# A four-layer sequence kernel: the lag of the second layer's attention goes from 12 to 14 heads, and its key masks are made one step later

## The chip, the cores and the metric

The kernel runs on one core of a Trainium2 chip. The metric is the device time of one execution in microseconds. The core has five engines with a queue of instructions each: TensorE (PE; its weight loads are shown as PEld), VectorE (DVE), ScalarE (ACT), GpSimd (POOL) and SyncE (SP), which here starts the DMAs. Each queue is worked off in its own order; between queues the program sets semaphores by hand.

## What is computed

Four layers run one after the other over x (4 x 256 x 128, handled as 1024 tokens of width 128), each steered by one condition vector per batch: an attention block with an MLP, a second attention block with rotary positions, a recurrent block with quantised weights, and a linear attention. Only the second layer (index 1) matters here. It has 16 heads of width 8 on 4 batches of 256 tokens, so 64 pairs of batch and head, numbered n = 16 x batch + head and called heads below:

```python
nx = _ada_rmsnorm(x, time_emb, w_norm1, t1_w1, t1_b1, t1_w2, t1_b2)
q = (nx @ wq + bq).reshape(b, s, N_HEADS, HEAD_DIM)
...
q = q * c + _rotate_half(q) * si
k = k * c + _rotate_half(k) * si
scores = jnp.einsum('bshd,bthd->bhst', q, k) / jnp.sqrt(jnp.float32(HEAD_DIM))
probs = jax.nn.softmax(scores, axis=-1)
attn = jnp.einsum('bhst,bthd->bshd', probs, v).reshape(b, s, D_MODEL)
x = x + attn @ wo + bo
```

## The kernel before

Everything is held in SBUF. The second layer's attention is one loop of STEPS = 86 steps, `for i in range(STEPS)`, written out once in each engine's block; a step has no barrier, so the engines are held together by semaphores alone. What an engine does in step i is a software pipeline over heads:

- TensorE: `scores1(i)` (L1097) makes the scores of head i with queries on the partitions: two matmuls on line L1107, into bank i % 2. `scores_less_max(i - LAG)` (L1119) makes the scores of an earlier head again, with keys on the partitions, and subtracts the row maxima by a second product: four matmuls, L1127 and L1128 in turn, into bank 2 + n % 2. Every fourth step `values1` (L1132) multiplies four heads' exponentials by the values (16 small matmuls, L1140). Once per 16 steps it makes the next batch's QKV product (`qkv1`, L1084), transposes its parts (`turn_part`, L1093), transposes the outputs (`turn_values`, L1150), and every eighth step the maxima of eight heads (`turn_max`, L1116).
- VectorE: `top1(i)` (L1706) takes the row maxima of head i from the first scores; it also does the rotary step and the low parts of the next batch.
- ScalarE, in this order in a step: `take_max` (a copy of the transposed maxima into mT, every eighth step), `exponents1(i - LAG)` (the exponential, L705, into pT1), early masks, `take_values` (a copy of the values' result into oT), `high_parts`, `take_part` (a copy of a transposed part of the next batch into kaT or qaT), `mask_key(i + 2)`, and `weave`, the row work of the third layer's condition, with a Silu in step 26. All of ScalarE's activations are recorded on the helper line L532 and are told apart by the tiles they write: the exponentials write `big` or `tab_` from a bank, the masks `kaM` from `kaT`, the values copies `area` from a bank, the maxima `mT`.

`mask_key(n)` (L644) copies the 32 rows of head n's key out of kaT into slot n % 16 of kaM, whose other rows are zero, so that a full-height matmul reads one head. It waits until `scores_less_max(n - 16)` has read the slot (a1_ST) and until the batch's keys are there (a1_taken). For the first batch the masks are made earlier, ahead of the loop and in steps up to 11. `scores1(n)` waits for `mask_key(n)` (a1_kM), for the maxima two heads back (a1_max) and for all four parts of the batch (a1_taken).

The places of the values and the outputs in the loop are counted from LAG: VALUES = LAG + 5, VALUES_TAKE = LAG + 6, OUT_TURN = LAG + 19, OUT_TAKE = LAG + 20. The maxima of eight heads have their own fixed places, 8, 9 and 10 steps behind the first of the eight. Banks 5 and 6 are shared by turns between maxima, QKV products, parts and outputs, in the order in which the loop comes to them (`shared_uses`, L348), and each use waits for the one two before it.

Of the kernel before, what the change touches and what calls it, by code (L numbers as in the profile page):

```python
# [35 lines left out]
H = 16  # L36
# [44 lines left out]
def cond_seq_kernel(nc, x, w0, w1, w2, wa2, w3, col, row, adr, tab, out):  # L81
    ctx = ExitStack()
    with ctx:
        sems = {}

        def S(name):

            if name not in sems:
                sems[name] = ctx.enter_context(nc.semaphore(name))
            return sems[name]  # L90
# [192 lines left out]
        USE, TOP, WORTH, SCALE, CLIP, TURN, TAKE, PRODUCT, RESULT = 2, 3, 4, 5, 6, 7, 8, 9, 10  # L283
        NH = NB * H

        LAG = 12
        STEPS = NH + 22
        MAX_PARTS, MAX_TURN, MAX_TAKE = 8, 9, 10
        VALUES, VALUES_TAKE, OUT_TURN, OUT_TAKE = LAG + 5, LAG + 6, LAG + 19, LAG + 20
        ATT_TURN, ATT_TAKE, ATT_OUT, ATT_ADD = 52, 53, 54, 56  # L290
# [37 lines left out]
        def octet(i, offset):  # L328

            return at_step(i, offset, 8, NH // 8)  # L330

        def quad(i, offset):

            return at_step(i, offset, 4, NH // 4)
# [7 lines left out]
        def of_batch(i, steps):  # L342

            b, j = i // H + 1, i % H
            return [len(steps) * b + n for n, at in enumerate(steps) if at == j and b < NB]
# [33 lines left out]
        def masked_key(n):  # L379

            r = head_rows(n)
            return kaM[r, n % H, :], kaT[r, n % H // 4, n // H % 2 * SEQ:(n // H % 2 + 1) * SEQ]
# [147 lines left out]
        def _(act):  # L530
            def acti(o, i, f, **kw):
                return nc.scalar.activation(o, i, f, **kw)  # L532
# [102 lines left out]
            def high_parts(m):  # L635

                b, i = m // 2, 1 - m % 2
                act.wait_ge(S("a1_rope"), QT * (b + 1))
                if b >= 1:
                    act.wait_ge(S("a1_part"), 4 * (b - 1) + 2 * (m % 2 + 1))  # L640
                acti(hi_of(i), rope_of(i, b).unsqueeze(2).to_broadcast([P, QT * H, 2, DH1]), ACT.Copy
                     ).then_inc(S("a1_hi"), 1)

            def mask_key(n):  # L644

                if n < 4:
                    act.wait_ge(S("kaM_zero"), 1)
                if n >= H:
                    act.wait_ge(S("a1_ST"), n - H + 1)
                act.wait_ge(S("a1_taken"), 4 * (n // H) + 2)  # L650
                dst, src = masked_key(n)
                acti(dst, src, ACT.Copy).then_inc(S("a1_kM"), 1)

            def take_part(n):
                act.wait_ge(S("a1_part"), n + 1)
                if n >= 8:
                    act.wait_ge(S("a1_kM" if n % 4 < 2 else "a1_ST"), H * (n // 4 - 1))
                acti(part_place(n), bank[shared_bank("part", n)][:, :].rearrange("p (g t) -> p g t", g=2), ACT.Copy
                     ).then_inc(S("a1_taken"), 1)
# [20 lines left out]
            def weave(i):  # L680
                if i == WEAVE["wa2"] - 1:
                    act.wait_ge(S("ada_piece"), ada_pieces("wa2"))
                    acti(a4[0][:, 0:ADA], a4[2][:, 0:ADA], ACT.Silu).then_inc(S("silu_row"), 1)
                for name in ADA_NAMES:
                    s = i - WEAVE[name]
                    if s == 0 and name == "wa0":
                        act.wait_ge(S("silu_row"), 1)
                        ada_square(name)
                    if s == 0 and name in ("wa1", "wa3"):
                        act.wait_ge(S("ada_piece"), ada_pieces(name))  # L690
                        ada_square(name)
                    if s == 0 and name in ("wa2", "wa4"):
                        act.wait_ge(S("ada_src"), {"wa2": 1, "wa4": 3}[name])
                        ada_square(name)
                    for p in at_step(s, RESULT, 2, len(splits(ADA_SHAPE[name][2]))):
                        ada_result(name, p)
                if i == WEAVE["wr"]:
                    act.wait_ge(S("ada_src"), 2)
                    ada_square("wr")

            def exponents1(n):
                act.wait_ge(S("a1_ST"), n + 1)
                if n >= 6:
                    act.wait_ge(S("a1_PV"), (n - 6) // 4 + 1)
                acti(pT1[n % 6], bank[2 + n % 2][:, :], ACT.Exp).then_inc(S("a1_exp"), 1)  # L705

            def take_max(o):
                act.wait_ge(S("a1_mT"), o + 1)
                acti(mT[:, o % 2, :], bank[shared_bank("max", o)][:, 0:SEQ], ACT.Copy).then_inc(S("a1_mTs"), 1)

            def take_values(g):
                act.wait_ge(S("a1_PV"), g + 1)
                if g >= 4:
                    act.wait_ge(S("a1_oT"), QT * (g // 4))
                acti(oT[:, g % 4, :], bank[4][:, 0:SEQ], ACT.Copy).then_inc(S("a1_o"), 1)

            def take_outputs(half):
                act.wait_ge(S("a1_aTmm"), half + 1)
                acti(aT1[half], bank[shared_bank("att", half)][:, :], ACT.Copy).then_inc(S("a1_aT"), 1)
# [5 lines left out]
            for i in range(4):  # L725
                mask_key(i)
            for i in range(STEPS):
                for o in octet(i, MAX_TAKE):
                    take_max(o)
                if 0 <= i - LAG < NH:  # L730
                    exponents1(i - LAG)
                if i + 4 < H:
                    mask_key(i + 4)
                for g in quad(i, VALUES_TAKE):
                    take_values(g)
                for m in of_batch(i, HIGH_STEP):
                    high_parts(m)
                for n in of_batch(i - 1, PART_STEP):
                    take_part(n)
                if H <= i + 2 < NH:  # L740
                    mask_key(i + 2)
                if i == ATT_TAKE:
                    take_outputs(0)
                weave(i)
# [143 lines left out]
        def _(pe):  # L888
# [208 lines left out]
            def scores1(n):  # L1097

                g, at = n % H // 4, n // H % 2 * SEQ
                pe.wait_ge(S("a1_taken"), 4 * (n // H) + 4)  # L1100
                pe.wait_ge(S("a1_kM"), n + 1)
                if n < 2:
                    pe.wait_ge(S("x_ready"), 2)
                else:
                    pe.wait_ge(S("a1_max"), n - 1)
                for q in range(QT):
                    m = mm(bank[n % 2][:, q * SEQ:(q + 1) * SEQ], qaT[:, g, at + q * P:at + (q + 1) * P],  # L1107
                           kaM[:, n % H, :], start=True, stop=True)
                m.then_inc(S("a1_S"), 1)
# [9 lines left out]
            def scores_less_max(n):  # L1119

                g, at = n % H // 4, n // H % 2 * SEQ
                pe.wait_ge(S("a1_mTs"), n // 8 + 1)
                if n >= 2:
                    pe.wait_ge(S("a1_exp"), n - 1)
                for k in range(QT):
                    to = bank[2 + n % 2][:, k * SEQ:(k + 1) * SEQ]
                    mm(to, kaM[:, n % H, k * P:(k + 1) * P], qaT[:, g, at:at + SEQ], start=True, stop=False)  # L1127
                    m = mm(to, msel[:, n % 8:n % 8 + 1].to_broadcast([P, P]), mT[:, n // 8 % 2, :],  # L1128
                           start=False, stop=True)
                m.then_inc(S("a1_ST"), 1)  # L1130
# [75 lines left out]
            for i in range(STEPS):  # L1206
                for o in octet(i, MAX_TURN):
                    turn_max(o)
                if i < NH:
                    scores1(i)  # L1210
                if 0 <= i - LAG < NH:
                    scores_less_max(i - LAG)
                for t in of_batch(i, QKV_STEP):
                    qkv1(t)
                for n in of_batch(i, PART_STEP):
                    turn_part(n)
                for g in quad(i, VALUES):
                    values1(g)
                for n in out_tile(i, OUT_TURN):
                    turn_values(n)  # L1220
                if i == ATT_TURN:
                    turn_outputs(0)
                if i == ATT_OUT:
                    outputs(0)
                weave(i)
# [869 lines left out]
```

## Time and profile before

| | us |
|---|---|
| median of 3 runs (535.45 to 535.69) | 535.58 |
| the profiled execution | 535.45 |
| its span in the profile | 533.7 |
| the loop, first scores to last values matmuls | 239.6 to 364 |
| TensorE busy over the span | 393.5 (74%) |
| VectorE busy | 367.3 (69%) |
| ScalarE busy | 293.7 (55%) |
| GpSimd busy | 129.9 (24%) |

The span is what lies between the first and last instruction; the 1.75 us beside it belong to the execution and are left as they are. No engine is busy all the time. The page's busy shares are means over stages with different limits, so for a change in one loop the stretch of that loop is to be read: who waits for whom there, and how far apart its steps are. The rows for that stand two sections below.

### The profile page before, as it was taken

To read this page: it belongs to the slowest core of one execution; us is meant where nothing else is said; L and a number is where in the kernel's file an instruction comes from. 1 tells how busy PE (TensorE), PEld (TensorE's weight loads), DVE (VectorE), ACT (ScalarE), POOL (GpSimd) and SP (SyncE) were. 2 spreads that over 40 slices of the span, in tenths; PEclk is the share of its full clock that TensorE was granted. 3 is DMA by queue.
4 is the path that set the end of the run, shared out by engine and by line. 5 is a ranking of instruction groups with operands and counts; after the bars stand their busy time and mean duration, and the time that the engine had idled before them with its cause. 6 is when DMAs were issued, how large, how long until landed. Compare 5 with 4: busy or idle time off the path is not lost.

```text
span 533.7 us, 7608 instructions
## 1 busy us (share of the span) xinstructions
PE 393.5 (74%) x2464; PEld 272.9 (51%) x2465; DVE 367.3 (69%) x937; ACT 293.7 (55%) x817; POOL 129.9 (24%) x125
## 2 busy tenths in 40 slices
PE   5989999999988799646886888898991531155564
PEld 5656576576555486434764566665461421004353
DVE  4478779779899852629774775822269459889794
ACT  1565565874673515355788688865521851275352
POOL 1000000000000037600764581400933022272101
PEclk9999999999999988856898999998797555555597
DMA  8940000000000000000000000000000000000001
GB/s 318 445 159 1 1 1 2 1 1 1 1 1 1 1 0 2 0 0 1 0 1 2 1 1 2 1 1 2 1 0 0 1 0 1 0 0 2 0 0 41
DMA packets 3838, 13.29 MB, mean 25 GB/s; under 512 B 372, under 2 KB 2420, under 8 KB 3284
## 3 DMA queue, kind: packets, MB, share of 16 engines
q1 hardware_dynamic: 3800, 12.81, 6.1%
q8 instruction: 21, 0.34, 0.3%
q14 instruction: 17, 0.14, 0.1%
HBM read 12.28 MB, written 0.52 MB: 24 GB/s over the span
## 4 chain that ended last, share of the span: by engine, by line
PE 53%; DVE 23%; ACT 13%; issue 8%; POOL 1%; DMA 1%; POOLq 0%; SPq 0%; ACTq 0%; DVEq 0%
PE bank L937 6%; ACT big L532 5%; PE bank L957 4%; PE bank L985 4%; PE bank L971 4%; DVE area L1405 3%; ACT area L532 3%; PE bank L1140 3%; DVE area L1408 3%; PE bank L1107 3%; PE bank L999 3%; PE bank L942 3%; DVE tab_ L1405 2%; PE bank L1056 2%; PE bank L1259 2%
## 5 line engine op out<-in xcount | busy, mean ns | idle before, releaser
L532 ACT ACTIVATE big<-bank,nmax 128x256 f32<-128x256 f32 x128 | 59.2, 473 | 29.8 <-DVE nmax L1557 16.3
L532 ACT ACTIVATE area<-bank 128x512 f32<-128x512 f32 (+4 forms) x84 | 43.2, 518 | 56.0 <-PE bank L942 16.2
L532 ACT ACTIVATE big<-bank 128x512 f32<-128x512 f32 (+1 forms) x84 | 43.0, 516 | 39.1 <-PE bank L985 15.1
L1706 DVE TENSOR_REDUCE nmax<-bank 128x2 f32<-128x512 f32 x64 | 43.7, 686 | 30.1 <-PE bank L1107 29.9
L1565 DVE COPY area<-bank 128x512 f32<-128x512 f32 x64 | 42.4, 684 | 10.2 <-PE bank L971 10.2
L448 POOL TENSOR_TENSOR rstd<-rstd,halves 128x2 f32<-128x2 f32 x4 | 2.8, 698 | 182.9 <-DVE rstd L1408 182.9
L1107 PE MATMUL bank<-kaM,qaT 128*128 128x256 f32 x128 | 33.6, 352 | 16.9 <-ACT kaT L532 5.2
L971 PE MATMUL bank<-tabs,big 128*128 128x128 f32 x256 | 37.6, 278 | 7.9 <-DVE big L1408 7.9
L971 PEld LDWEIGHTS bank<-tabs,big 128*128 128x128 f32 x256 | 29.8, 140 | 23.6 <-DVE big L1408 14.2
L1557 DVE TENSOR_REDUCE nmax<-bank 128x2 f32<-128x512 f32 x64 | 41.6, 683 | 0.4 <-PE bank L957 0.4
L1408 DVE TENSOR_SCALAR big<-big,rrec 128x256 f32<-128x256 f32 x128 | 36.5, 349 | 1.1
L937 PE MATMUL bank<-xT,w0s 128*128 128x256 f32 x128 | 33.9, 396 | 4.1 <-issue 4.1
L957 PE MATMUL bank<-area 64*128 64x256 f32 x256 | 36.3, 402 | 0.0
L1107 PEld LDWEIGHTS bank<-kaM,qaT 128*128 128x128 f32 x128 | 21.5, 211 | 28.1 <-issue 18.1
L985 PE MATMUL bank<-area 128*64 128x256 f32 x256 | 34.7, 392 | 0.6 <-ACT big L532 0.6
L1127 PE MATMUL bank<-qaT,kaM 128*128 128x256 f32 x128 | 34.0, 289 | 0.9 <-ACT big L532 0.5
L1274 PE MATMUL bank<-identb,area 128*128 128x128 bf16 x40 | 6.0, 309 | 38.1 <-DVE area L1408 38.0
L1128 PE MATMUL bank<-mT,msel 128*128 128x256 f32 x128 | 33.1, 282 | 0.0
L483 POOL TENSOR_SCALAR w2s<-w2s 128x768 f32<-128x768 f32 (+4 forms) x15 | 32.5, 2164 | 1.2
L957 PEld LDWEIGHTS bank<-area 64*128 64x128 f32 x256 | 22.0, 186 | 13.8 <-issue 12.0
L937 PEld LDWEIGHTS bank<-xT,w0s 128*128 128x128 f32 x128 | 22.3, 189 | 12.6 <-issue 10.6
L532 ACT ACTIVATE kaM<-kaT 32x256 fp32r<-32x256 f32 x64 | 26.4, 413 | 1.4
(226 smaller groups left out, 913.6 us busy)
## 6 DMA issues: line engine op xcount, KB each, us to landing
w2s<-w SPq DMA_DIRECT2D x1, 4352.0 KB, 26.6
rows<-row SPq DMA_DIRECT2D x1, 1600.0 KB, 10.9
w0s<-w SPq DMA_DIRECT2D x3, 512.0 KB, 6.9
w1s<-w SPq DMA_DIRECT2D x1, 1408.0 KB, 15.8
w0s<-w SPq DMA_DIRECT2D x1, 1024.0 KB, 12.9
xs<-x SPq DMA_DIRECT2D x1, 512.0 KB, 4.3
out<-tab_ SPq DMA_DIRECT2D x2, 256.0 KB, 2.3
tabs<-tab SPq DMA_DIRECT2D x1, 425.5 KB, 5.3
```

The source lines that it names most:

```text
L532: return nc.scalar.activation(o, i, f, **kw)
L937: m = mm(to[:, cc * SEQ:(cc + 1) * SEQ], part(w0s, W0, "qkv", at, at + P), rhs, start=True, stop=True)
L957: m = mm(bank[(2 * p + a) % 4][:, q * SEQ:(q + 1) * SEQ], qT[r, b % 2, c, q * P:(q + 1) * P], kT[r, b % 2, c, :], start=True, stop=True)
L971: m = nc.tensor.transpose(bank[4 + n % 2][:, k * SEQ + q * P:k * SEQ + (q + 1) * P], prob[:, n % 4, q, k * P:(k + 1) * P], ident)
L985: m = mm(bank[6][a * DH0:(a + 1) * DH0, 0:SEQ], vs[:, b % 2, k, (2 * c + a) * DH0:(2 * c + a + 1) * DH0], pT[:, n % 4, k, :], start=(k == ...
L1107: m = mm(bank[n % 2][:, q * SEQ:(q + 1) * SEQ], qaT[:, g, at + q * P:at + (q + 1) * P], kaM[:, n % H, :], start=True, stop=True)
L1127: mm(to, kaM[:, n % H, k * P:(k + 1) * P], qaT[:, g, at:at + SEQ], start=True, stop=False)
L1128: m = mm(to, msel[:, n % 8:n % 8 + 1].to_broadcast([P, P]), mT[:, n // 8 % 2, :], start=False, stop=True)
L1408: return V.tensor_scalar(o, a, s1, s2, op0, op1) if s2 is not None else V.tensor_scalar(o, a, s1, None, op0)
L1557: V.tensor_reduce(nmax0[:, n % 4, :], bank[n % 4][:, :].rearrange("p (q k) -> p q k", q=QT), AX, ALU.max, negate=True).then_inc(S("a0_max" ...
L1565: V.tensor_copy(pT[:, n % 4].rearrange("p k q -> p (k q)"), bank[4 + n % 2][:, :]).then_inc(S("a0_pT"), 1)
L1706: V.tensor_reduce(nmax[:, n // 8, :, n % 8], bank[n % 2][:, :].rearrange("p (q k) -> p q k", q=QT), AX, ALU.max, negate=True).then_inc(S(" ...
```

## The change

LAG becomes 14. `mask_key` is called for head i + 1 in step i instead of head i + 2, and waits for all four parts of its batch instead of two. `scores1` no longer waits for the parts itself. Everything that counts from LAG (values, outputs) moves two steps back with it; STEPS stays 86.

```diff
-        LAG = 12
+        LAG = 14
...
-                act.wait_ge(S("a1_taken"), 4 * (n // H) + 2)
+                act.wait_ge(S("a1_taken"), 4 * (n // H) + 4)
...
-                if H <= i + 2 < NH:
-                    mask_key(i + 2)
+                if H <= i + 1 < NH:
+                    mask_key(i + 1)
...
                 g, at = n % H // 4, n // H % 2 * SEQ
-                pe.wait_ge(S("a1_taken"), 4 * (n // H) + 4)
                 pe.wait_ge(S("a1_kM"), n + 1)
```

ScalarE's queue at the end of the first batch, steps 12 to 17: `big` and `tab_` from bank2 or bank3 are the exponentials of heads 0, 1, 2 and so on, `qaT` the part copies, `kaM` the masks of heads 16, 17 and on. Before:

```order
L532 ACTIVATE big<-bank2 128x512 [waits a1_ST]
L532 ACTIVATE big<-bank3 128x512 [waits a1_ST]
L532 ACTIVATE big<-bank2 128x512 [waits a1_ST]
L532 ACTIVATE qaT<-bank5 128x2x256 [waits a1_part]
L532 ACTIVATE kaM<-kaT 32x256 [waits a1_taken,a1_ST]
L532 ACTIVATE big<-bank3 128x512 [waits a1_ST]
L532 ACTIVATE qaT<-bank6 128x2x256 [waits a1_part]
L532 ACTIVATE kaM<-kaT 32x256 [waits a1_taken,a1_ST]
```

And after the change:

```order
L532 ACTIVATE big<-bank2 128x512 [waits a1_ST]
L532 ACTIVATE qaT<-bank5 128x2x256 [waits a1_part]
L532 ACTIVATE big<-bank3 128x512 [waits a1_ST]
L532 ACTIVATE qaT<-bank6 128x2x256 [waits a1_part]
L532 ACTIVATE kaM<-kaT 32x256 [waits a1_taken,a1_ST]
L532 ACTIVATE big<-bank2 128x512 [waits a1_ST]
L532 ACTIVATE kaM<-kaT 32x256 [waits a1_taken,a1_ST]
```

The first mask stood behind the exponentials of heads 0 to 2 and one part copy; it stands now behind those of heads 0 and 1 and both part copies. From there on each step has one exponential and one mask, as before.

TensorE's queue in step 33, around the first output transposes (L1150 before, L1149 after, since one line is gone; `nmx` are the maxima, `w1s,xT` the QKV product). Before, steps 32 and 33:

```order
L1150 MATMUL bank6<-tabs,area 128x128 [waits a1_taken,a1_o]
L1150 MATMUL bank6<-tabs,area 128x128 x3
L1116 MATMUL bank5<-tabs,nmx 128x128 [waits a1_norm,a1_nm]
L1116 MATMUL bank5<-tabs,nmx 128x128
L1107 MATMUL bank1<-kaM,qaT 128x256 [waits a1_max,a1_kM,a1_taken]
```

After the change, step 33 and the start of step 34:

```order
L1115 MATMUL bank5<-tabs,nmx 128x128 [waits a1_taken,a1_nm]
L1115 MATMUL bank5<-tabs,nmx 128x128
L1106 MATMUL bank1<-kaM,qaT 128x256 [waits a1_max,a1_kM]
L1106 MATMUL bank1<-kaM,qaT 128x256
L1126 MATMUL bank3<-qaT,kaM 128x256 [waits a1_exp,a1_mTs]
L1127 MATMUL bank3<-mT,msel 128x256
L1126 MATMUL bank3<-qaT,kaM 128x256
L1127 MATMUL bank3<-mT,msel 128x256
L1084 MATMUL bank6<-w1s,xT 128x384 [waits a1_taken,xT]
L1149 MATMUL bank5<-tabs,area 128x128 [waits a1_mTs,a1_o]
L1149 MATMUL bank5<-tabs,area 128x128 x3
L1106 MATMUL bank0<-kaM,qaT 128x256 [waits a1_max,a1_kM]
```

The output transposes moved from ahead of the maxima to behind them, and the first of them waits now for ScalarE's copy of the maxima (a1_mTs) instead of a part copy.

## Rows read from the trace of the kernel before

**Rows 1.** Table of stretches of the loop: length, busy per engine (count), granted clock, DMA
```profile
261.90:294.40 32.50, 24.60 (x193) 18.03 (x193) 20.87 (x45) 25.94 (x53) 20.09 (x12) 0.95 0.01 2
294.40:323.20 28.80, 24.12 (x207) 18.20 (x207) 21.95 (x50) 21.29 (x48) 19.34 (x12) 1.00 0.00 1
323.20:346.40 23.20, 20.32 (x182) 15.67 (x182) 17.43 (x33) 19.32 (x42) 5.70 (x10) 1.00 0.01 2
```

**Rows 2.** Timeline of PE: start, duration, instruction [idle before <- releaser]
```profile
294.38 0.50 PE L1107 MATMUL bank<-kaM,qaT 128*128 128x256 f32 x2 [0.68 <-ACT qaT L532]
294.72 0.28 PE L1127 MATMUL bank<-qaT,kaM 128*128 128x256 f32 x1
...
295.07 0.28 PE L1128 MATMUL bank<-mT,msel 128*128 128x256 f32 x1
...
342.24 0.47 PE L1107 MATMUL bank<-kaM,qaT 128*128 128x256 f32 x2 [0.66 <-ACT kaM L532]
```

**Rows 3.** Timeline of ACT, the same two places
```profile
295.39 0.60 ACT L532 ACTIVATE big<-bank 128x512 f32<-128x512 f32 x1 [0.62 <-PE bank L1128]
296.01 0.41 ACT L532 ACTIVATE kaM<-kaT 32x256 fp32r<-32x256 f32 x1
...
341.73 0.41 ACT L532 ACTIVATE kaM<-kaT 32x256 fp32r<-32x256 f32 x1
```

**Rows 4.** Timeline of PE: scores of heads 16, 48 and 63
```profile
261.92 0.50 PE L1107 MATMUL bank<-kaM,qaT 128*128 128x256 f32 x2 [1.27 <-ACT qaT L532]
...
323.18 0.51 PE L1107 MATMUL bank<-kaM,qaT 128*128 128x256 f32 x2 [0.42 <-ACT qaT L532]
...
346.39 0.50 PE L1107 MATMUL bank<-kaM,qaT 128*128 128x256 f32 x2
```

**Rows 5.** Timeline of ACT: other copies between exponential and mask
```profile
293.28 0.57 ACT L532 ACTIVATE big<-bank 128x512 f32<-128x512 f32 x1
...
294.35 0.42 ACT L532 ACTIVATE kaM<-kaT 32x256 fp32r<-32x256 f32 x1
...
298.45 0.39 ACT L532 ACTIVATE mT<-bank 128x256 fp32r<-128x256 f32 x1
...
328.35 0.60 ACT L532 ACTIVATE big<-bank 128x512 f32<-128x512 f32 x1 [0.60 <-PE bank L1128]
...
329.25 0.41 ACT L532 ACTIVATE kaM<-kaT 32x256 fp32r<-32x256 f32 x1
```

**Rows 6.** Timeline of ACT: the Silu block in step 26
```profile
281.33 0.40 ACT L532 ACTIVATE kaM<-kaT 32x256 fp32r<-32x256 f32 x1
281.74 1.28 ACT L532 ACT_TABLE_LOAD   x1
...
285.03 0.60 ACT L532 ACTIVATE big<-bank 128x512 f32<-128x512 f32 x1
```

**Rows 7.** Timeline of PE: QKV product, values of four heads, output transposes
```profile
263.67 0.81 PE L1084 MATMUL bank<-w1s,xT 128*128 128x384 f32 x2
264.41 1.07 PE L1140 MATMUL bank<-big,area 128*32 128x256 f32 x16
...
324.00 0.60 PE L1150 MATMUL bank<-tabs,area 128*128 128x128 f32 x4
```

**Rows 8.** Table of stretches, columns as in rows 1: busy time and clock
```profile
246.00:252.00 6.00, 2.93 (x10) 2.09 (x10) 5.83 (x19) 1.87 (x4) 0.00 (x0) 0.50 0.01 3
...
282.00:288.00 6.00, 2.11 (x13) 1.94 (x13) 2.04 (x3) 5.89 (x10) 0.48 (x2) 0.92 0.00 0
...
516.00:522.00 6.00, 2.97 (x20) 2.35 (x20) 4.52 (x19) 3.31 (x5) 1.27 (x2) 1.00 0.00 0
```

**Rows 9.** Timeline of PE: one matmul right after the long idle time
```profile
287.37 0.41 PE L1127 MATMUL bank<-qaT,kaM 128*128 128x256 f32 x1
```

**Rows 10.** Timeline of PE behind head 63: transposed scores of heads 55 and 63
```profile
353.29 0.39 PE L1127 MATMUL bank<-qaT,kaM 128*128 128x256 f32 x1
...
360.94 0.28 PE L1127 MATMUL bank<-qaT,kaM 128*128 128x256 f32 x1
```

## The prediction

> **What bounds the kernel now.** I read the page first: no engine is busy more than 74% of the span, and the diff touches only the second layer's attention loop. So I went to the table of stretches for that loop [rows 1]. Between the first score matmul of head 16 and the last one of head 63, no engine is near full: in 294.40 to 323.20 TensorE is busy 24.12 of 28.80 us, ScalarE 21.29, VectorE 21.95, at full clock. A loop whose engines all have air in them is held by waits, so the order of the queues decides, and the next view is the timeline of one step.
>
> One step i on TensorE is two matmuls of scores for head i (L1107), then four for head i-12 (L1127, L1128). The score matmuls start at 294.38, the first of the four at 294.72, the last at 295.07 [rows 2]. ScalarE's exponential of that head starts at 295.39 and the next key mask at 296.01, 0.41 long [rows 3]. Where TensorE is waiting for such a mask, it starts 0.10 after the mask's end: the mask begun at 341.73 ends at 342.14, the scores start at 342.24 [rows 2, 3]. One trip scores, transposed scores, exponential, mask, next scores is therefore 1.01 + 0.62 + 0.41 + 0.10 = **2.14 us**.
>
> Before the change this trip is spread over two steps: the mask of head n follows, on ScalarE, the exponential of head n-14, whose matmuls are in TensorE's step n-2. So it forces no more than 1.07 us per step. The real pace is 84.47 us for 47 steps (scores of head 16 at 261.92, of head 63 at 346.39 [rows 4]), 1.80 us each, and 1.55 in the last 15.
>
> **The change, part by part.** (1) LAG 12 to 14 moves exponential, transposed scores, values and outputs two steps later against the scores. (2) The mask moves from step i+2 to i+1. (3) TensorE's wait for the fourth part of a batch goes, ScalarE's mask waits for all four instead.
>
> Part 3 by itself costs nothing and gives little. In the new order the fourth part copy stands ahead of that mask on ScalarE anyway, so the stricter wait is met on arrival. What it removed shows as TensorE's idle time before the first scores of batches 1, 2 and 3: 1.27, 0.68 and 0.42 us [rows 2, 4], 2.4 together. They don't vanish: the copy and now the mask behind it still have to come first.
>
> Parts 1 and 2 together are the cost. The mask of head n now follows the exponential of head n-15, whose matmuls (lag 14) are in TensorE's step n-1. TensorE's step n begins with the scores of head n, which need that mask. Both queues run in order, so **the whole 2.14 us trip now lies between one step and the next**. The looser lag does not help, since the exponential stands ahead of the mask in the same queue; what is queued behind the waiting ScalarE is the very mask that TensorE waits for. The two steps of reserve that LAG gives to the transposed maximum (L1116 to L1128) buy nothing, as the loop has no idle time put down to it.
>
> The sum from head 16 to head 63:
> - 47 trips of 2.14: 100.6 us.
> - Values copies stand between exponential and mask: 328.35 to 329.25 is 0.90 against 0.62 [rows 5], 0.28 more; 11 of them fall here: 3.1.
> - Part copies likewise: 293.28 to 294.35 is 1.07, 0.45 more [rows 5]. There are 8, and 4 high-part copies of the same width, priced the same: 12 times 0.45 is 5.4. Their bounds are nothing (if ScalarE's overlap hides them) and 0.6 each.
> - The Silu block in ScalarE's step 26: the mask before it ends at 281.74, the next exponential starts at 285.03 [rows 6], 3.29 us. Of that 0.10 + 1.01 = 1.11 is the trip's own TensorE half, so 2.2 is added. Before, it hit harder (one piece of idle TensorE), which is in the 84.47.
> - TensorE's other work after the four matmuls is covered while ScalarE works: from the last of them (0.69 into the trip) to the next scores is 1.45 us, and the values take 1.0 [rows 7]. With a QKV product ahead (263.67 to 264.41, 0.74) it is 0.12 + 0.74 + 1.00 = 1.86, so 0.4 over, in steps 19 and 35: 0.8.
> - In step 33 the output transposes now wait for a bank that ScalarE's copy of the maximum frees one step later, after the trip's mask: 0.39 [rows 5] + 0.60 [rows 7] + 0.1 = 1.1, once.
> - The idle time at the Silu block probably drops TensorE's clock, as now: in 282 to 288 and after it [rows 8]. A matmul then takes 0.41 instead of 0.28 [rows 2, 9], and their distance grows from about 0.12 to 0.21, near 0.5 us a trip by estimate (four distances and one end). Two trips: 1.0; the bounds are 0 and the rival below.
>
> That is 114.2 against 84.47, **+29.7 us**.
>
> What lies outside. Up to head 16 I put nothing: steps 12 and 13 lose their four matmuls, but scores there are paced by VectorE's maxima; the first exponential now comes with its matmuls about 258.9, then copy, exponential, copy, mask (0.5 + 0.6 + 0.5 + 0.4 and small gaps) bring the scores of head 16 to about 261.9, as before. Bounds: 0.5 either way. Behind head 63, 14 transposed scores are left instead of 12; two heads late in that tail are 0.96 apart (353.29 to 360.94 for 8 of them [rows 10]), so +1.9. All later stages, the DMAs, GpSimd's and SyncE's queues keep their order and slide. GpSimd's weight rounding has slack in a longer loop.
>
> 535.45 (this execution; the median is 535.58) + 29.7 + 1.9 = **567.1 us**. With no surcharge but the Silu block it would be 100.6 + 2.2 + 1.9 - 84.5 = +20.2, 555.7.
>
> **Rivals.**
> A: the trip as above, but TensorE falls to 1.2 GHz for long. For it: with 2.3 us per step it is busy little more than half the time, and in 246 to 252 it stood at half clock with 2.93 of 6 us busy; the Silu block opens a gap near 3 us. Against: in 516 to 522 it held full clock at 2.97 of 6 [rows 8]. From head 28 on, 35 trips at 0.5 are 17.5 more, less the 1.0 in the sum: 583.6; for all 47 it is 589.6. The Trainium skill (TensorE: Matmul & The Clock Gate, section "What's actually happening") says that the throttled clock is the default and that activity releases it; by that alone this rival would be the forecast. The rows at equal busy time go both ways, so I leave it a rival.
>
> B: the change does what it seems to be for, faster. If the masks are always ready a step early, only the three idle pieces count and 535.45 - 2.4 = 533.1. The point that decides is a pace above 2.14 us per step: then the trip fits inside a step. The measured pace is 1.80, 1.55 where no batch is prepared, so it doesn't fit. It would need an exponential that does not wait for its own step.
>
> C: nothing moves (535.5): steps bounded by something else that I have not seen, so that two steps of reserve were never used. Against: with TensorE at 88% or less and the others lower in the stretches [rows 1], a loop that has no other bound must pay the trip.
>
> D: the trip is partly shorter than 2.14, by 0.3 say, because a wait of a different kind is inside my rows: 47 times 0.3 is 14 less, 553.
>
> **How the numbers follow.** Forecast 0.75 (557 to 574), A 0.14, D 0.05, B 0.03, C 0.03. The predicted time is the forecast's. The range 555 to 584 takes in the forecast whole, its bound without surcharges and A's case from head 28 on. Faster by over 0.2% (about what a measurement of this kernel can tell from no change) 0.03, within 0.03, slower 0.94.
>
> **What would show it.** Right: in the new timeline the scores of neighbouring heads 49 to 60 start about 2.1 to 2.4 apart; TensorE's idle time before the score matmuls is put down to ScalarE's kaM copy in nearly every step, and ScalarE's before each exponential to the L1127-type matmuls; scores of head 63 near 376; the tail behind them about 2 longer; stages behind unchanged in length. Wrong: a pace near 1.8 (B, C), a granted clock of 0.5 in long stretches of the loop (A), or a first loop half that already starts late.

## The result, and the profile after

The changed kernel takes **575.44 us** (median), against 535.63 before: 1.071 times as long, 95% interval 1.064 to 1.077. Forecast were 567.1 us and a range of 555 to 584. The profiled execution took 575.39 us, its span is 573.6, 39.9 more than before. Executions of one kernel differ here by up to 18 us, the long ones at a lower mean granted clock, so ratios of totals use undisturbed executions alone, and what the order of the queues costs is read from the loop's own timeline.

The table of stretches of the changed kernel, columns as in rows 1 (the clock is the third number from the end, 1.00 for full); the second stretch begins at the first scores of head 16, the last one at those of head 63:

```profile
238.60:260.50 21.90, 14.81 (x65) 11.40 (x65) 18.16 (x49) 13.53 (x31) 5.10 (x6) 0.70 0.00 1
260.50:292.40 31.90, 20.88 (x140) 14.52 (x140) 16.13 (x32) 20.12 (x39) 14.10 (x8) 0.89 0.00 1
292.40:323.20 30.80, 21.66 (x136) 16.29 (x137) 15.03 (x39) 14.68 (x33) 12.88 (x10) 0.78 0.00 1
323.20:344.30 21.10, 14.46 (x97) 10.10 (x96) 10.62 (x21) 11.40 (x24) 12.63 (x7) 0.83 0.00 1
344.30:381.40 37.10, 25.48 (x192) 18.72 (x192) 19.32 (x36) 21.92 (x46) 5.48 (x10) 0.91 0.00 1
381.40:401.00 19.60, 18.10 (x145) 11.99 (x146) 3.65 (x11) 9.55 (x19) 0.00 (x0) 0.91 0.00 1
```

ScalarE and VectorE do the same work as before in far more time (in 344.30 to 381.40 ScalarE is busy 21.92 of 37.10 us), and the granted clock of the loop is no longer 0.95 to 1.00 as in rows 1, but between 0.78 and 0.91.

Two plain trips in the changed kernel's timeline of TensorE, which answer to rows 2 (L1106 is the old L1107, L1126 and L1127 the old L1127 and L1128):

```profile
366.55 0.51 PE L1106 MATMUL bank<-kaM,qaT 128*128 128x256 f32 x2 [1.18 <-ACT kaM L532]
366.89 0.29 PE L1126 MATMUL bank<-qaT,kaM 128*128 128x256 f32 x1
...
367.25 0.28 PE L1127 MATMUL bank<-mT,msel 128*128 128x256 f32 x1
368.65 0.51 PE L1106 MATMUL bank<-kaM,qaT 128*128 128x256 f32 x2 [1.12 <-ACT kaM L532]
...
370.73 0.50 PE L1106 MATMUL bank<-kaM,qaT 128*128 128x256 f32 x2 [1.12 <-ACT kaM L532]
```

And ScalarE's timeline between them, which answers to rows 3:

```profile
367.56 0.60 ACT L532 ACTIVATE big<-bank 128x512 f32<-128x512 f32 x1 [1.06 <-PE bank L1127]
368.18 0.41 ACT L532 ACTIVATE kaM<-kaT 32x256 fp32r<-32x256 f32 x1
...
369.65 0.60 ACT L532 ACTIVATE big<-bank 128x512 f32<-128x512 f32 x1 [0.64 <-PE bank L1127]
370.27 0.41 ACT L532 ACTIVATE kaM<-kaT 32x256 fp32r<-32x256 f32 x1
```

The two engines take turns. Scores at 366.55, exponential at 367.56, mask at 368.18, next scores at 368.65: each waits for the other in every step, and a plain trip is 2.10 and 2.08 us. The list of waits from 238 to 410 us, the whole attention loop of the changed kernel, says the same in sum (us in total, times, longest):

```profile
DVE nmax L1705 <- PE bank L1106: 68.5, 49, 6.9
PEld bank L1106 <- ACT kaM L532: 54.4, 47, 3.2
PE bank L1106 <- ACT kaM L532: 41.3, 39, 2.8
ACT big L532 <- PE bank L1127: 40.8, 37, 2.0
...
ACT tab_ L532 <- PE bank L1127: 20.9, 18, 2.2
```

In the kernel before, from 238 to 366 us, the line for the same wait was:

```profile
PE bank L1107 <- ACT kaM L532: 3.5, 2, 2.8
```

Between the scores of heads 16 and 63 alone, 38.1 of TensorE's 38.5 idle us in the changed kernel are such waits for a mask. (Part of DVE's 68.5 us falls ahead of head 16, where VectorE waited in the kernel before too.)

Where the 39.9 us lie, from the starts of the first scores, heads 16 and 63, and the last values matmuls:

| | before | after | difference |
|---|---|---|---|
| ahead of the loop | 239.58 | 238.61 | -1.0 |
| head 0 to 16 | 22.34 | 21.85 | -0.5 |
| head 16 to 63 | 84.47 | 120.96 | +36.5 |
| head 63 to the last values | 16.17 | 21.08 | +4.9 |
| behind them | 171.14 | 171.10 | 0.0 |

### The profile page after: what moved, and what is told of

It reads as the page before. It is cut to its first block, busy times and chain, and to the rows that moved or that the text cites. A ratio compares the mean times of both kernels' runs of the same rounds, so it can differ in the third digit from the quotient of the medians.

```text
span 573.6 us, 7608 instructions
## 1 busy us (share of the span) xinstructions
PE 407.5 (71%) x2464; PEld 279.7 (49%) x2465; DVE 367.2 (64%) x937; ACT 295.3 (51%) x817; POOL 129.5 (23%) x125
## 4 chain that ended last, share of the span: by engine, by line
PE 52%; DVE 22%; ACT 13%; issue 9%; POOL 1%; DMA 1%; POOLq 0%; ACTq 0%; SPq 0%; DVEq 0%
PE bank L937 6%; PE bank L1106 5%; ACT big L532 4%; PE bank L985 4%; PE bank L957 4%; PE bank L971 4%; PE bank L1126 3%; ACT kaM L532 3%; PE bank L1127 3%; DVE area L1404 3%; PE bank L999 3%; PE bank L1139 3%; ACT area L532 3%; PE bank L942 2%; DVE area L1407 2%
## 5 line engine op out<-in xcount | busy, mean ns | idle before, releaser
L1705 DVE TENSOR_REDUCE nmax<-bank 128x2 f32<-128x512 f32 x64 | 44.0, 690 | 68.6 <-PE bank L1106 68.5
L532 ACT ACTIVATE area<-bank 128x512 f32<-128x512 f32 (+4 forms) x84 | 43.2, 517 | 56.0 <-PE bank L942 16.2
L1106 PE MATMUL bank<-kaM,qaT 128*128 128x256 f32 x128 | 37.5, 385 | 45.3 <-ACT kaM L532 41.3
L1106 PEld LDWEIGHTS bank<-kaM,qaT 128*128 128x128 f32 x128 | 23.5, 231 | 62.4 <-ACT kaM L532 54.4
L1126 PE MATMUL bank<-qaT,kaM 128*128 128x256 f32 x128 | 38.0, 316 | 0.7 <-ACT big L532 0.3
L1407 DVE TENSOR_SCALAR big<-big,rrec 128x256 f32<-128x256 f32 x128 | 36.5, 349 | 1.1
L1127 PE MATMUL bank<-mT,msel 128*128 128x256 f32 x128 | 37.0, 308 | 0.0
L1273 PE MATMUL bank<-identb,area 128*128 128x128 bf16 x40 | 5.9, 308 | 38.1 <-DVE area L1407 38.0
L1126 PEld LDWEIGHTS bank<-qaT,kaM 128*128 128x128 f32 x128 | 27.7, 216 | 3.8 <-issue 3.8
```

Of the source, the lines that this page charges most:

```text
L1407: return V.tensor_scalar(o, a, s1, s2, op0, op1) if s2 is not None else V.tensor_scalar(o, a, s1, None, op0)
L1705: V.tensor_reduce(nmax[:, n // 8, :, n % 8], bank[n % 2][:, :].rearrange("p (q k) -> p q k", q=QT), AX, ALU.max, negate=True).then_inc(S(" ...
```

## Experiments

The theory going in: the price is that a mask stands behind an exponential whose matmuls are in the step just before. Rivals: the lag itself; the mask copy's own time; and, for what exceeds the forecast, the clock. All loops below are from the first scores of head 16 to those of head 63, each in one profiled execution.

### The lag alone

```diff
-        LAG = 12
+        LAG = 14
```

> The kernel before with LAG = 14 alone; masks stay at head i + 2 in step i, all waits as before. Theory (the cost is the mask behind the exponential whose matmuls are in the step just before; two steps of distance are kept here): the trip still has two steps, so the pace from head 16 to 63 stays near 1.8 us (84 to 87 us in all), the tail is two heads longer (+1.9): 535 to 540 us. Rival (the lag itself costs, by bank order and a later values stage): 555 us or more, with waits on banks 5 and 6.

Measured: 80.90 us for the loop, less than the 84.47 before, and 19.5 for the tail. The stretches (loop, tail) of that kernel:

```profile
260.30:341.20 80.90, 67.56 (x563) 52.07 (x563) 60.43 (x128) 66.30 (x141) 45.52 (x34) 0.98 0.01 1
341.20:362.00 20.80, 18.12 (x166) 11.95 (x164) 3.74 (x12) 11.07 (x23) 0.00 (x0) 1.00 0.00 1
```

Its profiled execution took 528.77 us, the other three 541 to 547 at lower clocks, so its total decides nothing (before on that chip: 531.76 median). The rival falls: the lag doesn't cost in the loop, it gives 3.6 us there and takes 3.3 back in the tail. The expectation missed the gain: it had 84 to 87 us for the loop, and 1.9 more for the tail.

### The mask's place alone

```diff
-        LAG = 14
+        LAG = 12
```

(against the changed kernel)

> The changed kernel with LAG back at 12: masks at head i + 1, the wait for all parts on ScalarE, none on TensorE. Theory: the trip of 2.1 us lies between neighbouring steps just as in the changed kernel, so heads 16 to 63 take 118 to 123 us, the tail is as before: 571 to 575 us. Rival (lag is the cost): 533 to 540 us.

Measured: 586.21 us, 1.101 times the kernel before (1.091 to 1.111). The mask's place alone gives the whole loss and more. The size missed: 129.2 us for the loop, not 118 to 123, and with it the total, expected at 571 to 575. Its stretches:

```profile
260.90:390.00 129.10, 88.60 (x579) 62.94 (x579) 59.31 (x128) 68.39 (x142) 43.55 (x33) 0.80 0.00 1
390.00:408.00 18.00, 15.79 (x142) 10.66 (x143) 3.55 (x11) 10.15 (x23) 0.00 (x0) 1.00 0.00 1
```

At a mean clock of 0.80 against 0.86 in the changed kernel, the clock was the suspect.

### The mask ahead of the exponential, in the same step

```diff
+                if H <= i + 1 < NH and (i + 1) % H:
+                    mask_key(i + 1)
                 if 0 <= i - LAG < NH:
                     exponents1(i - LAG)
...
-                if H <= i + 1 < NH:
+                if H <= i + 1 < NH and (i + 1) % H == 0:
                     mask_key(i + 1)
```

(against the changed kernel: LAG 14, masks still for head i + 1)

> The changed kernel, with the mask of head i + 1 put ahead of the exponential on ScalarE in the same step (except the first head of a batch, whose parts come later in that step). LAG 14, same masks, same copies, same count. Theory: the exponential is no longer between its matmuls and the next mask, so the trip closes over two steps again; heads 16 to 63 take 84 to 90 us, in all 534 to 542 us. Rival (the mask in step i + 1 is too late whatever stands ahead of it, or the mask copy itself is the price): above 555 us.

Measured: 535.64 us, 1.006 times the kernel before (1.002 to 1.010); the loop takes 80.74 us, below the 84 to 90 expected and as short as with the lag alone. Swapping two neighbours in one queue takes back nearly the whole loss. The mask in step i + 1 is not too late as such, nor is its copy the price: what stood ahead of it was. TensorE's time waiting for kaM in that loop (38.1 us on the PE line in the changed kernel):

```profile
PEld bank L1108 <- ACT kaM L532: 15.4, 18, 2.7
PE bank L1108 <- ACT kaM L532: 10.2, 11, 2.5
```

### The changed kernel with TensorE kept busy

```diff
                 weave(i)
+                if 20 <= i < NH and i % 4 != 3:
+                    pe.wait_ge(S("a1_o"), (i - 20) // 4 + 1)
+                    for _ in range(10 if i % 4 else 6):
+                        mm(bank[4][:, 256:384], identb[:, :], identb[:, :], start=True, stop=True)
```

> The changed kernel with small extra matmuls into an unused part of bank 4 at the end of three of four steps from 20 on (10, 10 and 6 of 128 columns), in time in which TensorE waits for ScalarE anyway. They change nothing that is computed. Theory with a clock share (about 7 us of the loop come from stretches at 1.2 GHz): the granted clock of the loop goes from 0.85 to 0.95 or more and the total falls by 4 to 8 us, to 567 to 571. Rival (the clock share is small, or the low clock is not due to TensorE's idle time): within 1.5 us of the changed kernel, or slower by the filler.

The loop and the tail:

```profile
263.80:377.90 114.10, 87.50 (x850) 68.06 (x850) 59.91 (x127) 68.13 (x141) 42.61 (x33) 0.99 0.00 1
377.90:399.00 21.10, 18.13 (x165) 11.95 (x165) 3.64 (x11) 11.38 (x24) 0.00 (x0) 1.00 0.00 1
```

With 286 matmuls more, the loop is 6.9 us shorter: 114.10 instead of 120.96, at a granted clock of 0.99 instead of 0.86. The total didn't show it as forecast (573.29 median; 565.87 to 574.54; 1.071 times the kernel before, interval 1.058 to 1.084, the same ratio as the changed kernel's): in the profiled execution the stages behind the loop took 175.3 us instead of 171.1, the first 16 heads 1.5 more, and what lies ahead of them 1.9 more. So the expectation holds for the loop and misses for the total.

### The mask's place alone, with TensorE kept busy

The same extra matmuls in the kernel with LAG 12 and masks at i + 1, two steps earlier in the pattern of four:

```diff
-        LAG = 14
+        LAG = 12
...
+                if 18 <= i < NH and i % 4 != 1:
+                    pe.wait_ge(S("a1_o"), (i - 18) // 4 + 1)
+                    for _ in range(10 if i % 4 != 2 else 6):
+                        mm(bank[4][:, 256:384], identb[:, :], identb[:, :], start=True, stop=True)
```

> The kernel with LAG 12 and masks at head i + 1 (measured at 586 us, heads 16 to 63 in 129.2 us at a mean clock of 0.80), with the same small extra matmuls that held the clock up in the changed kernel. Theory (the order of the queues costs about 30 us, all beyond is the clock): heads 16 to 63 take 113 to 116 us at a clock of 0.95 or more, as with LAG 14, and the tail behind head 63 is 16 us as before. Rival (LAG 12 with late masks has a longer trip of its own): 120 us or more at full clock.

```profile
261.20:376.40 115.20, 91.58 (x872) 70.01 (x872) 58.77 (x128) 68.42 (x142) 43.22 (x33) 0.97 0.01 1
376.40:393.20 16.80, 15.14 (x140) 10.66 (x141) 3.55 (x11) 9.50 (x19) 0.00 (x0) 1.00 0.00 1
```

129.2 us became 115.2, 562.5 in all (one execution). So with the clock up, the loop takes 114 to 115 us at either lag: the order's price is near 30 us, and what the two kernels have beyond it, 7 and 14 us, goes with the clock. The split is good to about 1 us, since the extra matmuls lengthen a step here and there: step 34 takes 3.36 us with them and 2.82 without.

### A second copy between exponential and mask

```diff
+                if n >= H:
+                    if n >= H + 4:
+                        act.wait_ge(S("spare"), n - H - 3)
+                    acti(area[head_rows(n), 13640 + n % 4 * SEQ:13640 + (n % 4 + 1) * SEQ], src, ACT.Copy
+                         ).then_inc(S("spare"), 1)
                 acti(dst, src, ACT.Copy).then_inc(S("a1_kM"), 1)
```

(against the changed kernel with the extra matmuls)

> The changed kernel with the extra matmuls, and from head 16 on each mask is preceded by a second copy of the same rows into a spare place, 0.41 us of ScalarE per step. ScalarE is busy only 68 of 114 us there. Theory (ScalarE's whole time between the exponential and the mask lies in every trip): heads 16 to 63 take 47 x 0.42 = 20 us more, 132 to 136. Rival (ScalarE has air, and the copy goes into it): 114 to 119.

Measured: 131.54 us for the loop, 17.4 more, just under the 132 to 136 expected; the step between plain heads is 2.39 instead of 2.09. That makes 14.1 of the 17.4; most of the rest lies in the first four steps, ahead of the extra matmuls, which took 12.47 us at a mean clock of 0.59 instead of 8.83 at 1.00. ScalarE's timeline shows why it is 0.30 and not 0.41: the mask starts 0.32 after the copy ahead of it.

```profile
373.51 0.60 ACT L532 ACTIVATE tab_<-bank 128x512 f32<-128x512 f32 x1 [1.06 <-PE bank L1132]
374.13 0.42 ACT L532 ACTIVATE area<-kaT 32x256 f32<-32x256 f32 x1
374.45 0.40 ACT L532 ACTIVATE kaM<-kaT 32x256 fp32r<-32x256 f32 x1
```

ScalarE was busy only 60% of that loop and yet passed the added copy's 0.30 us on to every plain step. That is the trip's signature; outside such a trip the idle 40% would have taken the copy in.

### The waits alone

```diff
-                act.wait_ge(S("a1_taken"), 4 * (n // H) + 2)
+                act.wait_ge(S("a1_taken"), 4 * (n // H) + 4)
...
-                if H <= i + 2 < NH:
+                if H <= i + 1 < NH and (i + 1) % H == 0:
+                    mask_key(i + 1)
+                if H <= i + 2 < NH and (i + 2) % H:
                     mask_key(i + 2)
...
-                pe.wait_ge(S("a1_taken"), 4 * (n // H) + 4)
```

(against the kernel before)

> The kernel before with part 3 of the change alone: ScalarE's masks wait for all four parts, TensorE's scores for none, and only the first mask of a batch moves from step 16b - 2 to 16b - 1, where the fourth part has been copied. Theory: nothing, within 0.5% of the kernel before; heads 16 to 63 in 83 to 87 us. Rival (the removed wait was worth its idle time): 2 us or more faster.

Measured: 0.9997 times the kernel before (0.995 to 1.004), loop 84.02 us. The removed wait was worth nothing; it is met as a wait for kaM instead (1.68 us ahead of the scores of head 16, where the kernel before waited 1.27 for qaT).

### Towards a faster kernel

The theory says to lengthen the distance rather than shorten it. In the kernel before, the mask of head i + 2 was put ahead of the exponential:

```diff
+                if H <= i + 2 < NH:
+                    mask_key(i + 2)
                 if 0 <= i - LAG < NH:
                     exponents1(i - LAG)
...
-                if H <= i + 2 < NH:
-                    mask_key(i + 2)
```

> The kernel before (LAG 12, masks at head i + 2) with the mask put ahead of the exponential on ScalarE. Theory: the trip then closes over three steps instead of two, the long idle time behind the Silu block and the waits at the batch starts shrink; heads 16 to 63 in 79 to 83 us, 530 to 534 us in all on a chip where the kernel before takes 532 to 536. Rival (two steps of distance were already enough): no difference beyond 0.3%.

Loop 81.66 us, 2.8 less than before; total 0.986 times (0.978 to 0.994). The same kernel once more, and one with masks for head i + 3:

> The same kernel as the one with the mask of head i + 2 ahead of the exponential at LAG 12, which measured 1.4% faster than the kernel before (interval 0.6 to 2.2%). Theory: the gain is real and about 0.5 to 1% (in the traces the loop itself is 2.8 us of 535 shorter, the rest is a stage behind it that runs at another clock); 530 to 533 us against 534 to 536 before. Rival: the gain was luck of the clock behind the loop, and here it is under 0.3%.

> The same, with the mask made for head i + 3 in step i, still ahead of the exponential: the trip closes over four steps. Theory (three steps of distance already cover the Silu block and the batch starts as far as masks can): within 0.3% of the kernel with head i + 2. Rival (masks are still late somewhere): heads 16 to 63 another 2 us or more shorter than 81.7.

The repeat has its loop at 81.82 us, but totals of 526.85 to 540.11 (median 537.62, the kernel before 536.54), too far apart for a ratio; with head i + 3 the loop is 81.43 and the ratio 0.998 (0.993 to 1.002). So the loop is shorter by 2.7 to 3.0 us in three profiles, a further step of distance adds nothing to speak of, and whether the whole kernel gains is not settled: the stages behind the loop vary by more than the gain. The lowest single executions point that way, 527.28 and 526.85 us against 530.48 and 530.50 for the kernel before on the same chips, but they are picked out, not compared as groups.

## Why the prediction was right, and where it missed

- **The trip between neighbouring steps.** Right, and shown from three sides: alone it gives the loss, swapped with the exponential it is gone, lengthened by a copy it grows. Its length was forecast at 2.14 us from rows 2 and 3 and is 2.08 to 2.10 (the scores start 0.06 us after the mask's end, not 0.10); over 47 trips that is about 2 us too much. Of the signs named ahead, neighbouring heads from 49 to 59 start 1.95 to 2.38 apart, and the two steps behind them, with the clock down, take 3.02 and 2.80. The scores of head 63 came at 381.4, not near 376.
- **The surcharges on the trip.** The sum was 114.2 us, 1.0 of it for the clock; with the clock held up the loop took 114.10. Term by term, as steps of the kernel with extra matmuls (from the scores of one head to those of the next): with a values copy 2.37 against 2.09 (0.28, as forecast), with a part copy 2.60 and a high-part copy 2.61 (0.5 each, forecast 0.45), with QKV product and values 2.55 (0.46, forecast 0.4), the Silu step with its part copy 4.68 (2.1 for the Silu, forecast 2.2), the output transposes 3.58 (1.5, forecast 1.1). Step 34 was not in the sum: the second output transposes wait for VectorE to clear the QKV bank (0.94 us of idle TensorE in the changed kernel), and the step takes 2.82 there instead of 2.09. These misses and the trip's 2 us cancel, so the sum is as close to 114.10 as it is partly by luck.
- **The clock in the loop.** This is the term that was mis-sized: 1.0 us forecast, 6.9 found. The clock was expected to fall once, at the Silu block, for two trips. It fell again and again:

```profile
260.00:264.00 4.00, 2.63 (x14) 2.40 (x15) 1.69 (x5) 1.42 (x3) 3.83 (x4) 0.76 0.00 0
...
320.00:324.00 4.00, 2.88 (x16) 2.36 (x19) 1.60 (x4) 1.53 (x5) 1.02 (x3) 0.51 0.00 0
...
352.00:356.00 4.00, 3.31 (x34) 2.32 (x33) 3.01 (x7) 2.47 (x5) 0.00 (x0) 1.00 0.02 6
```

  Those are three of the changed kernel's stretches of 4 us, columns as in rows 1. A trip at half clock also costs more than the 0.5 us that I worked out. At 322.34 the scores start, and ScalarE's exponential comes at 324.03, 1.69 later instead of 1.01:

```profile
322.34 0.80 PE L1106 MATMUL bank<-kaM,qaT 128*128 128x256 f32 x2 [1.12 <-ACT kaM L532]
322.94 0.41 PE L1126 MATMUL bank<-qaT,kaM 128*128 128x256 f32 x1
...
323.58 0.41 PE L1127 MATMUL bank<-mT,msel 128*128 128x256 f32 x1
```

  So 0.68 for that trip; the scores pair itself stretches too, 0.80 instead of 0.51, which the estimate left out. Rival A was thus in part what happened, not for long stretches but in many short ones. The Trainium skill's rule (TensorE: Matmul & The Clock Gate, section "What's actually happening"), that activity is what releases the throttled clock, agrees with the run with extra matmuls: more work, 0.99 instead of 0.86, a shorter loop.
- **The tail.** Forecast +1.9, measured +3.3 at full clock (19.5 us in the kernel with the lag alone, 16.2 before) and 1.6 more in the changed kernel, whose tail began at half clock. The sum had two transposed scores at 0.96, which were not measured apart; it left out that a block of values (1.0) moves behind head 63 with them, and that the output transposes of step 66 wait there for the copy of the maxima, as they do in step 33. The three together would make 3.6, against the measured 3.3. From the kernel with the lag alone:

```profile
347.38 0.63 PE L1150 MATMUL bank<-tabs,area 128*128 128x128 f32 x4 [0.73 <-ACT mT L532]
```

- **Part 3 is worth nothing.** Right: 0.9997.
- **"The lag buys nothing."** Right for the changed order, as far as the runs tell it: with masks at i + 1 and the clock up, the loop takes 114.1 us at LAG 14 and 115.2 at LAG 12. Wrong for the order before: with masks at i + 2, LAG 14 gave 80.90 against 84.47. The prediction saw no idle time put down to the maxima and took it for proof that the reserve was useless. Where the gain sits: from the scores of head 24 to those of head 32, around the Silu block, it took 20.3 us before and 3.0 less with the lag alone. By what path the lag helps there (later exponentials against the same masks, or another order on banks 5 and 6) was not tried apart.
- **The stages before and behind.** Forecast 0 for the first 16 heads, measured -0.5; behind, 0.0. The 1.0 us by which the changed kernel's first scores came earlier has no part in the change: over all twelve profiles here they start between 237.95 and 241.60.

In sum: -1.0 - 0.5 + 29.6 (order) + 6.9 (clock in the loop) + 3.3 (tail) + 1.6 (its clock) = +39.9, where the forecast was +31.6.

## What to carry to other kernels

In hand-ordered queues, count for each producer and consumer how many steps lie between them when the way leads through a second engine's queue, with everything that stands ahead of the consumer's input there. One step of distance means that the full trip through both engines is the pace, however idle they are; over two steps the trip forces only half of itself on each, and other work may set the pace, as it did before the change (1.80 us a step, where the trip asked for 1.07). Moving an instruction past one neighbour in a queue can be worth more than moving a whole stage by two steps (here 40.2 us of the loop against 3.6), and a wait that is removed is worth nothing where the next one falls due at the same moment.

## What the runs showed of the hardware that was not expected

- The clock adds to a loop of turns taken. At full clock TensorE's share of a plain trip is 1.01 us, at half clock 1.69; the loop's mean granted clock was 0.98 before, 0.86 after, 0.80 with LAG 12 and late masks, and the extra matmuls brought the last two to 0.99 and 0.97.
- Stages with the same instructions take different times, and the longer ones have the lower granted clock. From the last values matmuls to the end of the span it took 166.2 us in the kernel with the lag alone, 171.1 before and after, and 177.0 with the masks' place alone:

```profile
360.70:526.90 166.20, 83.47 (x432) 53.33 (x432) 116.90 (x332) 76.13 (x217) 51.67 (x60) 0.69 0.01 4
```

```profile
406.20:583.20 177.00, 96.09 (x432) 60.05 (x432) 117.07 (x332) 76.43 (x217) 51.36 (x60) 0.63 0.01 4
```

  VectorE's and ScalarE's busy times agree within 0.3 us; TensorE's are 83.47 and 96.09. A change of 3 us ahead of such stages can't be read from totals, only from its own stretch.
- Two copies in a row on ScalarE start 0.32 us apart though each lasts 0.41, while a mask right behind an exponential of 0.60 starts 0.62 to 0.63 after it in 25 of 26 places of the changed kernel between 240 and 405 us, and 0.49 in one (at 354.57).
